# A decoder layer on eight cores: token-major x from TensorE transposes, the first norm applied before the query product, one form of the attention output, last products tile by tile

**Profiler page.** How to read it: one execution, slowest core, us unless ns; L and a number is a source line. 1 busy time by engine, 2 the same in 40 slices (tenths; PEclk the granted TensorE clock), 3 DMA queues, 4 the chain that set the end, 5 groups by cost and what they waited for, 6 DMA issues and landing times.

```text
span 81.9 us, 1642 instructions; the slowest of 8 cores (77.4 to 81.9 us)
## 1 busy us (share of the span) xinstructions
PE 71.1 (87%) x566; PEld 60.3 (74%) x566; DVE 49.5 (60%) x124; ACT 46.8 (57%) x108; POOL 44.2 (54%) x73
## 2 busy tenths in 40 slices
PE   6992959999729999999999899999999999999500
PEld 2380837787417868988867679999999999999400
DVE  0025252258903577969996779698777489723480
ACT  6005205341099198898888769799596674634000
POOL 5000004987790149995993999548998008230050
PEclk9999999999995699999999999999999999999985
DMA  0769899999520000000000000000000000110003
GB/s 15 122 206 220 145 380 296 290 343 220 212 76 5 0 0 0 0 8 0 8 4 0 0 8 0 0 0 0 0 0 8 0 0 0 64 64 0 0 0 128
DMA packets 2887, 5.78 MB, mean 71 GB/s; under 512 B 704, under 2 KB 1472, under 8 KB 2624
## 3 DMA queue, kind: packets, MB, share of 16 engines
q1 hardware_dynamic: 2880, 5.69, 25.0%
HBM read 5.16 MB, written 0.52 MB: 69 GB/s over the span
## 4 chain that ended last, share of the span: by engine, by line
PE 63%; DMA 16%; SPq 10%; issue 3%; DVE 2%; ACT 2%; POOL 1%; POOLq 1%; DVEq 0%; ACTq 0%
PE psum L1110 16%; DMA w_f<-w 16%; PE psum L1093 16%; PE psum L985 4%; PE psum L1058 4%; PE psum L1000 4%; PE psum L973 4%; PE psum L959 3%; PE psum L905 2%; PE psum L1023 2%; PE psum L1020 2%; SPq L230 2%; PE psum L1003 1%; SPq L220 1%; PE psum L986 1%
## 5 line engine op out<-in xcount | busy, mean ns | idle before, releaser
L321 POOL TENSOR_TENSOR probs<-probs,row_max 128x616 f32<-128x616 f32 x8 | 9.7, 1216 | 7.0 <-DVE row_max L656 7.0
L507 ACT ACTIVATE psum<-psum,small_c 128x256 f32<-128x256 f32 x18 | 8.0, 448 | 4.8 <-PE psum L1093 4.8
L1093 PE MATMUL psum<-xn_h,w_h 128*128 128x256 f32 x36 | 10.6, 293 | 0.0
L1110 PE MATMUL psum<-w_h,hid_h 128*128 128x256 f32 x36 | 10.4, 288 | 0.0
L738 DVE TENSOR_TENSOR hid_l<-psum,hid_h 128x256 fp32r<-128x256 f32 x18 | 7.3, 416 | 5.0 <-ACT hid_h L513 4.8
L1093 PE MATMUL psum<-xn_h,w_l 128*128 128x256 f32 x36 | 10.2, 283 | 0.0
L1110 PE MATMUL psum<-w_h,hid_l 128*128 128x256 f32 x36 | 10.2, 283 | 0.0
L1110 PE MATMUL psum<-w_l,hid_h 128*128 128x256 f32 x36 | 10.2, 283 | 0.0
L1093 PE MATMUL psum<-xn_l,w_h 128*128 128x256 f32 x36 | 10.2, 283 | 0.0
L649 DVE TENSOR_TENSOR probs<-psum,limit 128x616 f32<-128x616 f32 x8 | 6.4, 797 | 4.3 <-PE psum L973 4.2
L334 POOL TENSOR_TENSOR rstd<-mean_var,neg_half 128x1 f32<-128x1 f32 x4 | 2.2, 548 | 10.3 <-DVE mean_var L751 10.3
(11 more groups left out here) (111 smaller groups left out, 176.6 us busy)
## 6 DMA issues: line engine op xcount, KB each, us to landing
w_f<-w SPq DMA_DIRECT2D x2, 1152.0 KB, 14.1
wT<-w_att SPq DMA_DIRECT2D x4, 256.0 KB, 8.6
xs<-x_tok SPq DMA_DIRECT2D x2, 256.0 KB, 7.5
out<-resid SPq DMA_DIRECT2D x4, 128.0 KB, 1.7
rows_b<-rows SPq DMA_DIRECT2D x1, 384.0 KB, 8.3
xT<-x_t SPq DMA_DIRECT2D x2, 128.0 KB, 2.7
xT<-x_t SPq DMA_DIRECT2D x1, 256.0 KB, 6.0
ctxT<-ctx_t SPq DMA_DIRECT2D x1, 256.0 KB, 6.6
```

What stands on the lines that cost most here:

```text
L321: g.tensor_tensor(part, part, row_max[:, u].unsqueeze(2).to_broadcast([P, GH, KEYS]), ALU.subtract).then_inc(shifted, 1)
L507: s_.activation(up_out(n), up_out(n), ACT.Gelu, bias=small_c[:, c:c + 1]).then_inc(gelu_done, 1)
L1093: e = t_.matmul(up_out(n), w[:, d, cols], xp[:, b, kind, d], start=(d == 0 and w is w1_h and xp is xn_h), stop=(d == DT - 1 and w is w1_l))
L1110: e = t_.matmul(down_out(TOK * b + j), h[:, s, j * P:(j + 1) * P], w[:, c], start=(f == 0 and j == 0 and h is hid_h and w is w2_h), stop=( ...
```

**Timings so far.**

| what | value |
|---|---|
| time, median of 2 runs | 83.65 us (83.25 to 84.04) |
| the profiled execution's own time | 84.04 us |
| its span, slowest of 8 cores | 81.9 us (the cores: 77.4 to 81.9) |
| PE busy | 71.1 us, 87% |
| DVE busy | 49.5 us, 60% |
| ACT busy | 46.8 us, 57% |
| POOL busy | 44.2 us, 54% |
| row maximum over 128x616 on DVE (L656), mean of 8 | 786 ns |
| min with the mask's limit on DVE (L649), mean of 8 | 797 ns |
| loads of x by tokens (xs<-x_tok) | 2 of 256 KB |
| all hardware-queue traffic | 5.69 MB |

**Task.**

```python
def _L0_attn_ref(x):                       # x: 16 x 256 x 256
    scores = jnp.einsum('bid,bjd->bij', x, x)
    attn = jax.nn.softmax(scores, axis=1)
    return jnp.einsum('bij,bjd->bid', attn, x)
...
x = _layernorm(x + _L0_attn_ref(x))
# cross attention: 16 heads of 16, 77 keys per sequence, masked softmax, output product and bias
x = _layernorm(x + _L0_xattn_ref(x, ctx, ctx, mask, w_q, w_k, w_v, w_o, b_o))
# rms norm with two gammas, light (128) and heavy (1024) hidden units, exact gelu; the routing
# selects every one of the 256 tokens, so both branches are summed for every token
x = _layernorm(x + _L0_ffn_ref(x, ...))
```

**Change tried.**

- x by tokens is no longer loaded. TensorE transposes the loaded x by features (`turn_x`, eight 128x128 transposes), ScalarE copies the two full PSUM banks (`copy_x`). Two small loads become one, and the order of the loads changes.
- The first norm was folded away before: the query product took the transposed residual and query weights with their mean removed, and the factor rstd went into the exponential's scale; ScalarE normed x1 separately. Now VectorE norms x1 (`a_norm`), TensorE transposes x1, and the query product takes the plain weights.
- For tiles 0 and 1 the product with the values had the probabilities as the stationary operand (`attend`), with a column of ones that gave the row sums, then a normalisation and a transpose (`turn_att`). Now all four tiles have the values stationary (`attend_turned`), with the row sums by `sum_rows` on VectorE, their inverses widened and transposed, as tiles 2 and 3 had it before.
- The down products of the last three hidden blocks are done for tile 2, then for tile 3 (`down_last`). The last stage's outputs lie in four PSUM banks' parts instead of two banks.
- Every engine's order is rearranged around this.

```diff
-DOWN_BANKS = (3, 7)
+DOWN_BANKS = (3, 3, 7, 5)
+LAST = 3
...
             for d in range(DT):
                 sp.dma_start(xT[:, 0, d], x_t[:, 0, d]).then_inc(xt_loaded[d], 16)
-            sp.dma_start(xs[:, 0], x_tok[:, 0]).then_inc(x_loaded[0], 16)
             sp.dma_start(xT[:, 1], x_t[:, 1]).then_inc(xt_last_loaded, 16)
             sp.dma_start(ctxT[:, :, :, :], ctx_t).then_inc(ctx_loaded, 16)
             sp.dma_start(wT[:, 1], w_att[:, 1]).then_inc(wk_loaded, 16)
+            sp.dma_start(wT[:, 2], w_att[:, 2]).then_inc(wv_loaded, 16)
+            sp.dma_start(consts_c[:, :], consts).then_inc(consts_loaded, 16)
             sp.dma_start(wT[:, 0], w_att[:, 0]).then_inc(wq_loaded, 16)
-            sp.dma_start(xs[:, 1], x_tok[:, 1]).then_inc(x_loaded[1], 16)
-            sp.dma_start(marks_c[:, :], marks).then_inc(marks_loaded, 16)
-            sp.dma_start(wT[:, 2], w_att[:, 2]).then_inc(wv_loaded, 16)
             sp.dma_start(mask_sb[:, :, :], mask).then_inc(mask_loaded, 16)
...
-            def copy_wq_mean():
-                act.wait_ge(wq_summed, 1)
-                s_.activation(wq_mean[:, :], psum[:, TURN_BANK, 0:D], ACT.Copy).then_inc(wq_mean_ready, 1)
+            def copy_x(b):
+                act.wait_ge(x_turned, b + 1)
+                s_.activation(xs[:, b].rearrange("p j d -> p (j d)"), psum[:, X_BANKS[b], :], ACT.Copy).then_inc(x_copied, 1)
...
-            def normed_x1(t):
-                act.wait_ge(x1_shift, t + 1)
-                act.wait_ge(a_added, t + 1)
-                s_.activation(x1[:, t], resid[:, t], ACT.Identity, scale=rstd[:, A, t:t + 1], bias=shift_x1[:, t:t + 1]
-                              ).then_inc(x1_ready, 1)
...
             a_exponentials(0)
+            copy_x(0)
             a_exponentials(1)
             a_exponentials(2)
+            copy_x(1)
+            a_exponentials(3)
             copy_k()
...
+            copy_x1t(0)
+            copy_q(0)
+            copy_x1t(1)
+            high_w1(0, 0)
+            high_w1(1, 0)
+            copy_q(1)
+            high_w1(0, 1)
             copy_v(0)
...
             exponentials(0)
+            copy_x1t(2)
             copy_v(1)
...
+            def a_norm(t):
+                dve.wait_ge(a_rstd, t + 1)
+                v.tensor_scalar(x1[:, t], resid[:, t], mean_var[:, A, t, 0:1], rstd[:, A, t:t + 1],
+                                ALU.subtract, ALU.mult).then_inc(x1_ready, 1)
...
             def c_residual(t):
-                dve.wait_ge(down_done, FC * (t // TOK + 1))
+                if t < TOK:
+                    dve.wait_ge(down_done, FC)
+                else:
+                    dve.wait_ge(last_down_done, t - TOK + 1)
...
             mask_scores(1)
+            a_norm(3)
             row_maxima(1)
             mask_scores(2)
+            sum_rows(0)
             row_maxima(2)
             mask_scores(3)
+            sum_rows(1)
             row_maxima(3)
...
+            def turn_x(b):
+                if b == 0:
+                    pe.wait_ge(ident_ready, 2)
+                    for d in range(DT):
+                        pe.wait_ge(xt_loaded[d], 16)
+                else:
+                    pe.wait_ge(xt_last_loaded, 16)
+                for j in range(TOK):
+                    for d in range(DT):
+                        e = t_.transpose(psum[:, X_BANKS[b], j * D + d * P:j * D + (d + 1) * P],
+                                         xT[:, b, d, j * P:(j + 1) * P], ident[:, :])
+                e.then_inc(x_turned, 1)
...
-            def sum_wq():
-                pe.wait_ge(mean_w_set, 1)
-                pe.wait_ge(wq_loaded, 16)
-                for d in range(DT):
-                    e = t_.matmul(psum[:, TURN_BANK, 0:D], mean_w[:, :], wT[:, 0, d],
-                                  start=(d == 0), stop=(d == DT - 1))
-                e.then_inc(wq_summed, 1)
...
-            def turn_r(t):
-                pe.wait_ge(a_added, t + 1)
+            def turn_x1(t):
+                pe.wait_ge(x1_ready, t + 1)
...
+            def down_last(j):
+                for n in range(SEQS * FC - LAST, SEQS * FC):
+                    if j == 0:
+                        down_ready(n)
+                    e = add_down(n, j)
+                e.then_inc(last_down_done, 1)
...
             a_score(0)
+            turn_x(0)
             a_score(1)
             a_score(2)
+            turn_x(1)
             a_score(3)
             a_context(0)
+            a_context(1)
             project_k()
...
+            a_context(2)
+            turn_x1(0)
+            a_context(3)
             query(0)
...
+            turn_x1(1)
             score(0)
             query(1)
             score(1)
+            project_v(0)
+            turn_x1(2)
+            score(2)
             project_v(1)
...
-            down(15)
-            down(16)
-            down(17)
+            down_last(0)
+            down_last(1)
```

More of the change, by code:

```diff
@@ L46 @@
 LIMIT = 1e30
+FLAT_TILES = 0
+FLAT_UNITS = FLAT_TILES * GROUPS
 WARM_UP = 10
@@ L64, with decoder_layer @@
 W2_PART = 3
-RM_AT, BLK_AT, MARKS = 2, 4, 8
-def decoder_layer(nc, x_tok, x_t, ctx_t, w_att, rows, small, mask, marks, w1, w2, out):
+HM_AT = SMALL
+RM_AT, BLK_AT = HM_AT + 2, HM_AT + 4
+CONSTS = HM_AT + 8
+def decoder_layer(nc, x_t, ctx_t, w_att, rows, consts, mask, w1, w2, out):
     with ExitStack() as stack:
@@ L191, in decoder_layer @@
         limit_ready, b2_ready = sem("limit_ready"), sem("b2_ready")
-        r_turned, r_copied, q_done, q_copied = (sem(n) for n in ("r_turned", "r_copied", "q_done", "q_copied"))
+        x1_turned, x1t_copied, q_done, q_copied = (sem(n) for n in ("x1_turned", "x1t_copied", "q_done", "q_copied"))
         scored, masked, maxed, shifted, exped, p_turned, p_copied = (
@@ L350, in low_w2 @@
                 g.tensor_tensor(w2_l[:, c], w2_f[:, c], w2_h[:, c].bitcast(F32), ALU.subtract).then_inc(w2_low, 1)
-            set_v_ones()
             a_power(0)
             set_limit()
-            centre_wq()
-            x1_offset(0)
+            a_power(1)
             spread_k(0)
+            a_power(2)
+            a_power(3)
+            add_bo(0)
+            shift(0)
             spread_k(1)
[L360 to L365, removed]
             shift(1)
             add_bo(1)
+            spread_v_rest(0)
             shift(2)
+            spread_v(0)
             shift(3)
-            spread_v_rest(1)
             shift(4)
             low_w1(0, 0)
-            a_power(2)
-            low_w1(1, 0)
             shift(5)
-            a_power(3)
+            join_b2()
+            spread_v_rest(1)
             shift(6)
-            low_w2(0)
             spread_v(1)
             shift(7)
+            low_w1(1, 0)
+            n_power(0)
             low_w1(0, 1)
-            n_power(0)
-            x1_offset(2)
             n_power(1)
+            low_w2(0)
             low_w2(1)
-            add_bo(2)
             low_w1(1, 1)
-            low_w1(0, 2)
-            x1_offset(3)
-            low_w1(1, 2)
             low_w2(2)
             b_power(0)
-            join_b2()
+            low_w1(0, 2)
+            low_w1(1, 2)
+            add_bo(2)
             add_bo(3)
             low_w2(3)
+            low_w2(4)
+            low_w2(5)
             n_power(2)
-            low_w2(4)
-            n_power(3)
-            low_w2(5)
             b_power(1)
             low_w2(6)
+            n_power(3)
+            low_w2(7)
             b_power(2)
-            low_w2(7)
             low_w2(8)
@@ L541, in _ @@
             copy_p(1)
+            copy_x1t(3)
+            high_w1(1, 1)
             exponentials(3)
+            copy_inverse(0)
+            copy_p(2)
             copy_q(3)
-            copy_p(2)
-            high_w2(0)
+            high_w1(0, 2)
+            high_w1(1, 2)
+            copy_p(3)
             exponentials(4)
-            copy_p(3)
-            high_w1(0, 2)
-            copy_att(0)
-            high_w1(1, 2)
+            exponentials(5)
             copy_p(4)
-            exponentials(5)
+            copy_inverse(1)
             exponentials(6)
-            copy_att(1)
             copy_p(5)
@@ L563, in _ @@
             high_light(0, 0)
+            high_light(0, 1)
             gelu(0)
+            copy_inverse(3)
             high_hidden(0)
-            high_light(0, 1)
             gelu(1)
-            copy_inverse(3)
-            normed_x1(3)
+            gelu(2)
             high_hidden(1)
-            gelu(2)
+            high_w2(1)
             high_hidden(2)
-            high_w2(1)
             gelu(3)
+            high_w2(2)
+            gelu(4)
             high_hidden(3)
-            gelu(4)
+            gelu(5)
             high_hidden(4)
-            gelu(5)
+            high_hidden(5)
             gelu(6)
-            high_w2(2)
-            high_hidden(5)
+            high_hidden(6)
+            gelu(7)
             high_heavy(1, 0)
             high_heavy(1, 1)
-            high_hidden(6)
-            gelu(7)
```

(182 more changed lines are left out.)

282 lines of the change are left out of this document (88 added, 194 removed).

**Predicted.** The load of w1 was taken to bound the kernel until 22.65 us, TensorE from 24 us on. Terms -2.0 - 1.1 + 0.3 - 0.6 + 0.8 = -2.6 us gave 81.0 us, between 79.0 and 83.2.

**After the run.** The edit cost 3.2% of the run time.

The changed kernel takes 86.10 us (median of 13 executions, 85.76 to 87.22) against 83.88 us for the kernel before (median of 12). The ratio is 1.032, with a 95% interval from 1.027 to 1.037: slower by 3%. It leaves out executions in which one die's cores took over 1% longer than the other's at a lower clock, or which took over 1.5% more than the fastest of their kernel. The forecast was 81.0 us and faster.

The account below looks back on a forecast made before the run.

Parts of the forecast that it names:

- I count nothing for the clock: TensorE behind the wait for w1: idle about two microseconds and a clock drop stay as before, so no gain counted.
- The load of w1: Load queue before the attention stage: 0.52 MB less ahead of w1 at 267 GB/s, landing near 20.7 us, gain 2.0 us.
- The value product with the values stationary: Attention stage, four units: TensorE time per unit from 1.06 to 0.78 us, 1.1 us less in all.
- VectorE's extra row sums: Attention stage: four more row sums, about 0.79 us each, and two norms, not wholly hidden; 0.8 us new TensorE idle time.
- The sum of the forecast terms: Whole kernel: -2.0 - 1.1 + 0.3 - 0.6 + 0.8 = -2.6 us, so 81.0 us.
- the +0.3 us for the moved products: Around the wait for w1: one value product moves behind it, one context product ahead of it, costing 0.3 us.
- The strongest way to the other side: Attention stage: VectorE limits, query gaps open, clock drops again, about 2 us more, some 85.5 us; slower by over 2%: 0.10.
- The tail under the last products: Kernel end: tile 2's residual and statistics run under tile 3's products, 0.6 us less.

**Why the prediction was wrong.**

The main cause of the measured outcome: on most cores the changed kernel loses the full TensorE clock for good. The granted clock falls from 1.00 to 0.81 at 9.4 to 9.9 us and stays there. Within one execution the cores that fell took 83.1 to 84.0 us and those that didn't 76.0 to 76.7 us, some 7.5 us for the same program. What brings it is the early stretch of TensorE. The transposes of x and the earlier arrival of the second sequence's x leave TensorE an unbroken run of float32 products on data from about 5 us on, where the kernel before waited 0.2 to 3.1 us for x; no run separates the two. With both taken back and the rest of the change kept, no core of 32 fell. With a single wait of 1.1 us put into that run the changed kernel took 79.86 us, 0.962 of the kernel before (0.953 to 0.972), and with 1.1 us of bf16 products of ones in the same place 79.66 us; no core of 64 fell. In the kernel before, with 3.6 us of float32 products of x in its gap and nothing else changed, 30 cores of 32 fell and it took 95.59 us; with as long a filling of bf16 ones 83.06 us, and none of 80 fell.

Three things stay open. First, three extra float32 products of x in the changed kernel, in place of the ones, still lost the clock in 5 executions of 6, but on 18 cores of 48 only, against 88 of 104; and of two cores of one execution with nearly the same unbroken run from 4.98 us on, one fell and one didn't. So the position against the other engines, or of the cores against each other, may matter too, and no run separates these. Second, the products of ones differ from those of x in type and in values, and no run tells which of the two spares the clock. Third, that the quantity behind it is current was not measured. The Trainium skill, "TensorE: Matmul & The Clock Gate", Part 1, says so of its 13/16 limiter, and that operands of all ones don't trip it; the 0.81 and the two runs with ones agree. The Trainium skill says in the same place that the whole die falls. Here the measurement decides otherwise: cores 0, 1 fell and cores 2, 3 did not in the profiled execution.

Point by point:

- "I count nothing for the clock": this is the step that failed. I took the clock for a thing that only an idle TensorE loses, and looked for gaps. The drop that came needs the opposite, and the prediction had no term for it. It was worth 6.2 to 6.4 us by medians (86.10 against 79.86 us with the wait and 79.66 us with the ones), which is the whole way from a gain to a loss.
- The load of w1, forecast 2.0 us earlier and still awaited by TensorE for about 2 us: undersized. The first split of w1 began at 16.5 to 18.8 us on the eight cores instead of 19.0 to 22.7 us, 3.1 us earlier in the mean. On core 2 (18.65 instead of 22.65 us) it no longer held TensorE, whose longest wait between 14 and 20 us was 0.6 us. The forecast kept that idle stretch and the short drop to half the clock behind it; both are gone there, with a mean clock of 0.999. With the loads of x by tokens put back in place of the transposes, a core waited for w1 until 22.25 us again, and the kernel took 82.15 us, 2.3 us more by medians and 0.8 us by the fastest executions.
- The value product with the values stationary, 0.78 us for 1.06 us a unit: right, 0.36 + 0.42 us in the changed kernel too, on a core at full clock.
- VectorE's extra row sums, forecast to cost 0.8 us of new TensorE idle time in the attention stage: too much. On a core at full clock TensorE was idle 0.72 of 26.50 us there (busy 25.78), against 0.53 of 25.20 us in the kernel before, so some 0.2 us is new. Its waits for the attention outputs and the rms norm were 0.5, 0.5 and 0.2 us. A row sum took 784 ns, near the 0.79 us assumed.
- The sum of the forecast terms was -2.6 us. With the clock kept, the change brought -3.7 us (79.86 against 83.57 us) even with the added wait in it. So the sum without the clock was right in sign and too small. By the traces the earlier w1 and the smaller idle time are parts of what it lacked; the +0.3 us for the moved products was not measured by itself.
- The strongest way to the other side named 85.5 us by VectorE as the limit and a second drop to half the clock. The time is near what was measured, by luck, as the mechanism is another: on the slow cores VectorE was busy 21.4 of 26.5 us and TensorE 25.9, and no slice of their clock fell to half.
- The tail under the last products, forecast 0.6 us: right. From the start of the last product to the end of the span it was 5.3 to 5.6 us on the cores of the kernel before and 4.7 to 4.9 us on those of the changed kernel.

**What to carry to other kernels.**

Read the list of cores before any timeline: a span that splits into two groups by granted clock is no question of waits. If the clock stays at 0.81 rather than falling to 0.5 in some stretches, look for an unbroken run of dense products on data ahead of the drop, not for idle time. A short wait, or cheap products on constants, in the first dense stretch can then be worth far more than it costs: here 1.1 us bought 6.2. Filling an early wait of TensorE with real work wasn't free here, with all eight cores running, and what such a change is worth otherwise is read from the cores that kept their clock.

**What the runs showed that I had not expected.**

- Cores fall in pairs: in all 148 cores at the low clock, the partner (0 and 1, 2 and 3, 4 and 5, 6 and 7) was at the low clock too, and different pairs fell in different executions of one kernel. No run tells whether the two share a cause or a clock.
- Once down to 0.81, no core of the profiled execution came back before its end, also not after waits of 0.5 and 0.6 us. On core 1 TensorE had nothing more to do from 79.5 us on, and the granted clock was still 0.81 from 82 to 83 us.
- A core at 0.81 can fall further to 0.5 with TensorE busy. Busy time by stretch of core 2 of the kernel before with its gap filled by products of x:

```profile
30.00:36.00 6.00, 6.00 (x54) 5.20 (x51) 4.97 (x8) 4.49 (x10) 5.09 (x7) 0.81 0.01 3
36.00:42.00 6.00, 6.00 (x38) 5.45 (x41) 2.88 (x5) 4.12 (x8) 3.98 (x5) 0.55 0.00 0
42.00:48.00 6.00, 6.00 (x30) 5.22 (x27) 2.59 (x5) 2.68 (x5) 3.00 (x4) 0.50 0.01 4
```

TensorE shows no idle time from 30 to 48 us, and the clock halves all the same. No run explains it.
